# Attention and gated MLP of a small language-model tower: counted loops written out step by step

**Profile.** One profiled execution on the slowest core, in us unless ns is written; L12 is line 12 of the kernel. 1 busy time (PEld: TensorE's weight loads), 2 busy tenths in 40 slices (PEclk: granted clock), 3 DMA queues, 4 the chain that ended last, 5 costly groups with the idle time before them and its releaser, 6 DMA issues. The chain is left out here.

```text
span 1081.6 us, 29016 instructions
## 1 busy us (share of the span) xinstructions
PE 858.3 (79%) x7781; PEld 619.3 (57%) x7782; DVE 791.1 (73%) x2415; ACT 586.2 (54%) x1327; POOL 688.9 (64%) x944
## 2 busy tenths in 40 slices
PE   3998278888888888398888611799999999999862
PEld 1665157666766677256555411566667666677641
DVE  4799568888888886357877823688877777778982
ACT  3588334444444443456566210566666667677872
POOL 6685257777777774204677674456667676677695
PEclk9999679999999998599999955899999999999997
DMA  7950000000000000102233233223222323233782
GB/s 181 273 138 15 1 1 2 0 0 0 0 0 0 0 0 2 44 21 70 91 109 110 98 123 98 77 64 89 85 87 86 89 86 95 82 93 100 213 248 81
DMA packets 72575, 79.79 MB, mean 74 GB/s; under 512 B 12410, under 2 KB 66006, under 8 KB 72502
## 3 DMA queue, kind: packets, MB, share of 16 engines
q1 hardware_dynamic: 59386, 49.96, 17.0%
q0 software_dynamic: 12256, 28.89, 8.2%
q10 hardware_dynamic: 860, 0.08, 0.1%
HBM read 45.76 MB, written 33.06 MB: 73 GB/s over the span
## 5 line engine op out<-in xcount | busy, mean ns | idle before, releaser
L2019 PE MATMUL bank<-W,hT 128*128 (+1 forms) x1278 | 151.8, 251 | 19.4 <-issue 7.7
L2019 PEld LDWEIGHTS bank<-W,hT 128*128 128x128 f16 x1278 | 107.3, 97 | 74.7 <-issue 39.6
L2006 PE MATMUL bank<-W,exT 128*128 (+3 forms) x710 | 141.8, 331 | 0.6
L958 POOL TENSOR_TENSOR rn<-ms,neghalf 128x24 f32<-128x24 f32 x32 | 133.4, 4168 | 3.3 <-POOL ms L955 1.2
L1932 POOL DMA_INDIRECT y_tok<-y,dest_i x110 | 117.0, 1064 | 21.6 <-issue 21.6
L2268 DVE BATCH_NORM_STATS2 est<-h 128x6 f32<-128x384 f32 x142 | 79.2, 558 | 57.4 <-ACT h L2069 55.9
L1360 POOL DMA_INDIRECT x_rows<-xp,slot_i x96 | 95.8, 998 | 34.7 <-issue 27.6
L2069 ACT ACTIVATE h<-bank 128x384 f32<-128x384 f32 x142 | 69.5, 489 | 67.8 <-PE bank L2006 63.3
L2077 ACT ACTIVATE hT<-bank 128x384 f16<-128x384 f16 x142 | 69.5, 490 | 52.2 <-PE bank L2039 49.5
L1479 PE MATMUL bank<-xnT,w 96*128 96x512 f16 x384 | 87.6, 386 | 2.0 <-ACT xnT L1452 2.0
L1928 POOL TENSOR_TENSOR ers<-eva,neghalf 128x1 f32<-128x1 f32 x142 | 80.6, 567 | 12.0 <-POOL eva L1920 0.2
(11 more groups left out here) (324 smaller groups left out, 2040.5 us busy)
## 6 DMA issues: line engine op xcount, KB each, us to landing
xin<-x_rows SPq DMA_DIRECT2D x110, 130.0 KB, 2.1
x1buf<-y_tok SPq DMA_DIRECT2D x32, 288.0 KB, 3.8
x_rows<-xp SPq DMA_DIRECT2D x8, 512.0 KB, 3.1
xin<-x_rows SPq DMA_DIRECT2D x32, 128.0 KB, 2.7
W<-in_L_ffn_fc_w SPq DMA_DIRECT2D x14, 288.0 KB, 5.8
out<-hbuf SPq DMA_DIRECT2D x32, 96.0 KB, 2.7
W<-in_L_ffn_fc_w SPq DMA_DIRECT2D x14, 192.0 KB, 5.0
W<-in_L_ffn_fc_w SPq DMA_DIRECT2D x28, 96.0 KB, 5.1
```

The lines of the kernel that those rows point to most:

```text
L958: pool.tensor_tensor(rn[:], ms[:], v.neghalf[:, 0:NQ], ALU.pow).then_inc(s.a_rn, 1)
L2006: mm = pe.matmul(HP[m][:, 0:FH], xT[0:rows, m, c, :], w[0:rows, b, :], start=(j == 0), stop=(j == len(PACKED) - 1))
L2019: mm = pe.matmul(YP[m][:, 0:D], hT[:, m, a, c * P:(c + 1) * P], w[:, b, c, :], start=(j == 0 and c == 0), stop=(j == 2 and c == FK - 1))
```

**Old kernel.**

| what | value |
|---|---|
| median of three runs | 1084.32 us |
| profiled execution, span of the core | 1083.29 us, 1081.6 us |
| instructions in the span | 29016 |
| busy, whole span | PE 858.3 (79%), DVE 791.1 (73%), POOL 688.9 (64%), ACT 586.2 (54%) |
| busy in attention, 200 to 300 us | PE 87.67, DVE 83.89, POOL 73.03, ACT 43.81 us |
| busy in the MLP, 486.84 to 506.43 us (one step) | PE 17.61, DVE 15.35, ACT 12.44, POOL 7.52 us |
| starts of the MLP's copies of xnT on ACT, one per step | 453.18, 470.36, 490.37, 509.96, 530.58, 551.15, 572.23, 592.54 us |
| granted TensorE clock | 1.00 from 150 to 400 us, 0.78 from 400 to 440 us, 1.00 from 520 to 560 us |
| instruction queues | 33 + 40 packets, 0.54 + 0.33 MB |

**Reference program.**

```python
# x: 4 x 1024 tokens, width 192; 12 heads of 16
x_norm = rmsnorm(x, ln_w)
latent = silu(x_norm @ w_comp)                       # 128 wide
q, k, v = split(latent @ w_qkv)
q, k = rope(rmsnorm(q, qn_w)), rope(rmsnorm(k, kn_w))
q_f, k_f = elu(q) + 1, elu(k) + 1
kv_input = einsum('blhd,blhe->blhde', k_f, v_f) * gate * dt
kv_states = cumsum(kv_input / df, axis=1) * df        # along the sequence
z_states = cumsum(k_f * dt / df, axis=1) * df
out = einsum(q_f, kv_states) / clip(sum(q_f * z_states), 1e-5)
x = x + rmsnorm(out, memn_w) @ w_proj * silu(latent @ w_outgate)
xn = rmsnorm(x, ffn_ln_w)
x = x + silu(xn @ w1) * (xn @ w2) @ w3                # hidden width 512
# then: layernorm, top-3 routing to 16 experts, experts
```

**Modification.** A new helper, all_steps, calls the same step function for every step with plain integers. Attention and the MLP use it in place of run_steps on all four compute engines. The queue of row stores in the MLP (SyncE) keeps its loop, and preparation and experts are as they were.

```diff
+def all_steps(step, tiles, last, width):
+
+    for n in range(tiles + last):
+        q, k = n // width, n % width
+
+        def tile(behind):
+            m = k - behind
+            if not 0 <= q * width + m < tiles:
+                return None
+            return q * width + m, m % width, q + m // width
+        tile.slot = k
+        tile.now = n
+        tile.turn = q
+        step(tile)
@@ attend
         def pipeline(eng, step):
-            run_steps(eng, step, NT, 4)
+            all_steps(step, NT, 4, 4)
@@ ffn
         def pipeline(eng, step, last=2):
-            run_steps(eng, step, NG, last, width=2)
+            all_steps(step, NG, last, 2)
```

**Effect.** The edit saved 0.93% of the run time.

The changed kernel took 1072.92 us in the median of five runs (1072.12 to 1078.81), against 1084.32 us (1080.74 to 1085.39) before. The ratio is 0.9907, with a 95% interval of 0.9879 to 0.9935. A second comparison on another occasion gave 1072.66 us against 1082.56 us, ratio 0.9907 (0.9888 to 0.9925). The medians of the first comparison differ by 11.4 us; by both ratios the gain is about 10 us.

A forecast was written before the change was run, and what follows sets the result against it. Attention was taken as bound by hand-overs between VectorE and TensorE. From 1084.3 us it took 2.9 (attention jumps), 1.2 (MLP jumps) and 0.4 (MLP constants), giving 1079.8 us, with 1073 to 1085 us for 8 times in 10.

The forecast's parts named there:

- the ring of hand-overs: Attention: steps are bound by hand-overs between VectorE and TensorE, both busy for over 80% of the stretch, without slack.
- The jump: Attention: the branch at the end of each loop turn costs about 0.41 us net; seven turns give 2.9 us.
- The register work in attention: Attention: working out wait values and offsets is hidden by the engines' sequencers, so nothing is counted for it.
- the constants: MLP: plain integers in place of register values may give a few tenths of a us, 0.4 us in the sum.
- three jumps: MLP: loop ends cost some 0.4 us each; three turns give about 1.2 us.
- The other stages do not move: Outside attention and the MLP: no change in time, so nothing is counted there.
- The rival that the clock is the whole story: Whole kernel, from the experiments: most of the 11.4 us comes from when TensorE's clock falls and rises; no chance given.
- The way to the slower side: Attention: fetching straight code costs 0.41 us in each of 28 steps, about 1093 us; slower by over 0.5% had 0.10.

**Why the prediction was right in its direction and too small.**

**The main cause.** The kernel became faster by about 10 us of 1084, and 7.7 us of that are shown to lie in the steps that were written out. In 28 attention steps and in the MLP, jumps back to the start of a loop's body and register instructions had stood on the ring of hand-overs between VectorE, TensorE and ScalarE, and steps written out with constants take them away: 5.1 us in attention (251.95 to 246.87 us for those 28 steps) and 2.6 us in the MLP (139.36 to 136.78 us). With attention alone written out the kernel took 0.9949 of its time (0.993 to 0.9967); with the MLP alone it took 0.9987 (0.9973 to 1.0001), which leaves no change possible, but its steps fell in the trace all the same. The other 3.3 us of the 10.9 us between these two profiles (the kernel before, and the changed kernel in a run of 1072.42 us) lie where no loop was written out: 2.4 us in the passage between the two stages, with the granted clock at 0.75 in place of 0.63, and 0.9 us in the experts.

The prediction gave 1079.8 us and its highest chance (0.54) to a change within 0.5%; what came, faster by 0.9%, had 0.36.

**The jump: right, and rightly sized.** The prediction put 0.41 us net on each of the seven turns of attention's loop (a turn is one pass of its body, 4 steps), 2.9 us in all. From steady steps of 8.90 us, 251.95 - 28 x 8.90 = 2.75 us was the price of the turns. Only six of the seven follow a jump back. The first slow step, where the loop is entered, took 9.44 us too, but the step behind it took 8.52 us and not 8.75 us, so it cost some 0.2 us net. That the slow step is mostly the jump and not the register work of a new turn was shown by a loop of 8 steps a turn: its fifth step, which has the register work and no jump, took 9.07 us, against 9.45 us at a jump of the shorter loop.

**The register work in attention: the step that failed.** The prediction said that the sequencers hide it, since VectorE needed 2.00 us and 1.99 us from one instruction to another in a written-out and in a looped step. That reading was true and of the wrong place. The price stood on another engine and at one instruction: TensorE's first score matmuls began 0.20 us after the copy of k that they wait for, with "issue" as the reason (a wait for nothing that the profile shows), and begin 0.11 us after it now. The register instruction for another wait's value stood behind the waits for the copies of q and k. Steps took 8.90 us in place of 8.80 us, 28 x 0.10 = 2.8 us. With all loops kept and the waits reordered so that this instruction came before those for q and k, the gap was 0.14 us and the steps were 8.84 us. So the order of waits is shown for 0.06 us of the 0.10 us; the other 0.04 us goes with the loop, by what is not known.

**Against that, 0.5 us.** 246.87 - 28 x 8.80 = 0.47 us is left in the changed kernel, 0.29 us of it in one step of 9.09 us that comes at the same place in all three profiles with attention written out. What it is stays open.

**The MLP: the constants mis-sized.** The prediction put 1.2 us on three jumps (three turns of the loop) and 0.4 us on constants, 1.6 us in all; the stretch gained 2.6 us, and with the MLP alone written out 2.5 us. Steady steps went from between 20.31 and 21.08 us to a flat 19.95 us. The jumps are fewer than counted. VectorE's pipeline in the MLP is one step deeper than the text ahead of the prediction has it: VectorE writes out 4 steps and loops two turns, like TensorE and GpSimd, so these three jump back once, and ScalarE twice.

The missing part is mostly the constants. Two of the four steady steps before hold no jump of any engine and took 20.57 and 20.31 us (20.28 and 20.29 us with attention alone written out), so a looped step costs at least 0.33 us over 19.95 us without one. Four such steps are 1.3 us by this estimate, where the prediction had 0.4 us. One place where it shows is VectorE, with many short dependent instructions. Its timeline before, in its first looped step and on into the second, with no jump between:

```profile
531.65 0.23 DVE L1618 TENSOR_SCALAR sc<-bank 128x64 f32<-128x64 f32 x1 [2.07 <-PE bank L1551]
...
536.17 1.02 DVE L1681 SCALAR_TENSOR_TENSOR hbuf<-bank,hbuf 128x384 f32 x2
```

and written out:

```profile
523.76 0.22 DVE L1634 TENSOR_SCALAR sc<-bank 128x64 f32<-128x64 f32 x1 [2.07 <-PE bank L1567]
...
527.71 0.55 DVE L1697 SCALAR_TENSOR_TENSOR hbuf<-bank,hbuf 128x384 f32<-128x384 f32 x1
```

From the scores to the addition into hbuf it took 4.52 us and takes 3.95 us. TensorE waits for that addition, 1.05 us before:

```profile
537.25 0.43 PE L1510 MATMUL bank<-before,mats 128*128 128x64 f32 x2 [1.05 <-DVE hbuf L1681]
```

and 0.56 us after:

```profile
528.87 0.41 PE L1526 MATMUL bank<-before,mats 128*128 128x64 f32 x2 [0.56 <-DVE hbuf L1697]
```

At VectorE's one jump the addition into hbuf came 0.51 us late with "issue", in the longest step (21.08 us). No run changed jumps and registers apart in the MLP, so the split is an estimate.

**"The other stages do not move": not borne out in the passage.** The two profiles differ by 3.3 us there. The 0.9 us of the experts are within the scatter: their stretch took 487.3 to 489.1 us in the four profiles of kernels that keep the loops of both stages, and 488.2 to 490.4 us in the four of the others. The passage between attention and the MLP took 39.3 to 39.7 us with a granted clock of 0.75 in five profiles: of the changed kernel, of either half alone, of the kernel with only the waits reordered, and of the one with 8 steps a turn on all engines but VectorE. It took 39.95 us at 0.72 in the other profile of the changed kernel, and 41.66 and 41.41 us at 0.63 in the kernel before and in the one with 8 steps a turn on all four. The same 221 matmuls there kept TensorE busy for 23.77 us before and 21.60 us after, which is most of the 2.4 us. In a stretch of 10 us that begins 8.5 us behind attention's last full step the granted clock was 0.67 before and 0.83 after. So some 2 us there go with how early TensorE's clock falls at the end of attention, and this differs between kernels that all keep their loops too. Whether writing out the stages makes the better case come more often, or the profiles met it by chance, stays open. The rival that the clock is the whole story falls: the step times change at a granted clock of 1.00, and follow the part that is written out.

**The way to the slower side: not taken, but real.** The prediction feared that straight code would have to be brought in for every step, for a time of 1093 us. It was brought in (32 packets on the instruction queues from 159.6 to 400 us in the same profile of the changed kernel, 6 before), and no step there was longer than 8.80 us by more than 0.29 us. What does cost is a jump back over too long a body: with 8 steps a turn VectorE stood still for 2.74 us at a jump, steps there took 11.72 and 11.90 us, and the kernel became slower (1.0028, 1.0011 to 1.0044). With VectorE alone back at 4 steps a turn those steps took 9.24 and 9.42 us, the instruction packets on one queue between 200 and 340 us fell from 11 to one, and the kernel was faster than before (0.9963, 0.9947 to 0.9979).

**What to carry to other kernels.**

To price the loops on a tight ring of engines, time steps from one start of an instruction to the next, at a jump and inside a turn, and look on every engine for matmuls or copies that start late with "issue" beside them; a pair of rows on one engine says nothing of the others. If a loop has to stay, put waits whose values come from registers ahead of the wait that ends last (0.06 us a step here). Do not lengthen a loop's body to save jumps without looking at each engine's first instruction behind the jump: here one engine's longer body cost 2.9 us a jump, where a jump of the short body costs 0.4 us. And look at the stretches that the change does not touch: a third of the difference between two profiles lay there.

**What the runs showed of the hardware that was not expected.**

- A register instruction behind the wait that ends last cost 0.06 us on the path, though what it computes was known long before (gap 0.20 us, 0.14 us with it ahead of that wait; steps 8.90 and 8.84 us).
- VectorE's jump back over 8 steps of attention brought 2.74 us of standstill, with 5 packets on an instruction queue in the 12 us around it; over 4 steps there was neither such a standstill nor a packet (none from 200 to 340 us in the kernel before).
- The same program can meet TensorE's lower clock level in a step where another run of it does not: one step of attention took 12.21 us at a granted clock of 0.68 in one profile and 9.25 us at 1.00 in the next.
